# Layer 0 of a compressed interaction network: single fp32 matmuls for the three-way split, freed buffers, and changes at both ends of the kernel

### What is the reference?

```python
def _cin_layer(x0, xi, W):
    Wr = W.reshape(F0_, Fi, Fn)                       # F0_ = 64; Fi = 64, 128, 128; Fn = 128
    return jnp.einsum('bid,bjd,ijn->bnd', x0, xi, Wr)
...
h = x                                                 # x: 512 x 64 x 16
for W in (W0, W1, W2):
    h = _cin_layer(x, h, W)
    outs.append(h)
z = jnp.sum(jnp.concatenate(outs, axis=1), axis=-1)   # 512 x 384
h = jnp.concatenate([z, dense_ctx], axis=1)           # 512 x 400
h = jnp.maximum(h @ W_top1 + b_top1, 0.0)
h = jnp.maximum(h @ W_top2 + b_top2, 0.0)
y = h @ W_top3
```

### What was edited?

`SPLIT` and all that belongs to it are gone: every contraction of layer 0 is a single fp32 matmul. Gone with it are 23 ACT copies z_hi, 23 DVE subtractions z_lo, the one w0_hi copy and the w0_lo subtraction. The freed memory holds 12 z buffers in place of 9 and 6 tmp buffers in place of 4. The first selected rows go to four PSUM banks, all eight matmul instructions in one go, and are copied out in halves; two warm-up matmuls are dropped. Slots 12 and 14 of tile 5 turn from P to Q. In the last tile the fold is spread over three slots beginning one earlier, and DVE writes h1_hi itself instead of ACT. Group 2's transpose, the loads of w2 and those of the top network move in their slots.

```diff
-WARMUP = 9
+WARMUP = 7
-ZBUFS = 9
-ZHBUFS = 4
-SPLIT = [
-    [], [], [16],
-    [9, 10, 11, 12, 13, 14, 15, 16],
-    [0, 2, 3, 6, 7, 8, 9, 10, 11, 12, 13, 14, 15, 16],
-]
+ZBUFS = 12
...
-TMPS = 4
+TMPS = 6
...
-    "FDPDPVPDPDPDPDPD",
+    "FDPDPVPDPDPDQDQD",
...
-HEAD = [None, 5, 1, 5, 0]
+HEAD = [None, 4, 1, 5, 0]
-XT_AT = [None, 3, 1, 5, 0]
+XT_AT = [None, 3, 0, 5, 0]
-W2_SLOT, W2_STEP, W2_LATE = 34, 4, 6
-TOP_SLOT, TOP_STEP = 98, 4
+W2_SLOT, W2_STEP, W2_LATE = 24, 5, 7
+TOP_SLOT, TOP_STEP = 101, 3
...
+        xa_first, xb_first = [gx[:, 0:F], small[:, 0:F]], [yq[:, 1, 0:F], yq[:, 2, 0:F]]
...
-            act.wait_ge(selected, 3)
-            copy(xa[:, 0, 0:P], xa_out, base_act)
+            for h in range(2):
+                act.wait_ge(selected, 1 + h)
+                copy(xa[:, 0, h * F:(h + 1) * F], xa_first[h], base_act)
...
-            dve.wait_ge(selected, 4)
-            nc.vector.tensor_copy(xb[:, 0, 0:P], xb_out).then_inc(base_dve, 1)
+            for h in range(2):
+                dve.wait_ge(selected, 3 + h)
+                nc.vector.tensor_copy(xb[:, 0, h * F:(h + 1) * F], xb_first[h]).then_inc(base_dve, 1)
...
# fold_last: step 0 needs the D quads before NARROW - 2, step 1 those before NARROW - 1
-                    dve.wait_ge(acc_half, 2 * ACC_INDEX[NARROW - 1])
+                    dve.wait_ge(acc_half, 2 * (ACC_INDEX[NARROW - 3] + 1))
...
-                    dve.wait_ge(acc_half, 2 * (ACC_INDEX[NARROW - 1] + 1))
+                    dve.wait_ge(acc_half, 2 * (ACC_INDEX[NARROW - 2] + 1))
...
+                    nc.vector.tensor_tensor(h1_hi[:, t % 2, :], acc[:, 0:N], acc[:, N:2 * N], ALU.add).then_inc(h1_hi_ready, 1)
                     nc.vector.tensor_tensor(h1[:, t % 2, :], acc[:, 0:N], acc[:, N:2 * N], ALU.add).then_inc(fold, 1)
...
-                if s == NARROW - 2:
-                    fold_last(0)
-                if s == NARROW - 1:
-                    fold_last(1)
-                    fold_last(2)
+                if NARROW - 3 <= s < NARROW:
+                    fold_last(s - NARROW + 3)
...
-                        if s == STEP_SLOT[g][j] and j - LO_LAG in SPLIT[g]:
-                            z_low(g, j - LO_LAG)
...
# contract
-                if n in SPLIT[g]:
-                    i = SPLIT_INDEX[g, n]
-                    pe.wait_ge(z_lo_ready, i + 1)
-                    if i == 0:
-                        pe.wait_ge(w0_lo_ready, 1)
-                    hi, lo = z_hi[:, i % ZHBUFS, 0:WIDTH[g]], z_lo[:, i % ZHBUFS, 0:WIDTH[g]]
-                    nc.tensor.matmul(out, w0_hi[:, n, :], hi, start=first, stop=False)
-                    nc.tensor.matmul(out, w0_lo[:, n, :], hi, start=False, stop=False)
-                    nc.tensor.matmul(out, w0_hi[:, n, :], lo, start=False, stop=last).then_inc(z_used, 1)
-                else:
-                    wait_product(pe, g, n)
-                    nc.tensor.matmul(out, w0[:, n, :], z[:, zi % ZBUFS, 0:WIDTH[g]], start=first, stop=last).then_inc(z_used, 1)
+                wait_product(pe, g, n)
+                nc.tensor.matmul(out, w0[:, n, :], z[:, zi % ZBUFS, 0:WIDTH[g]], start=first, stop=last).then_inc(z_used, 1)
```

More of the change, by code:

```diff
@@ L51 @@
 NT0 = BLOCK // 2 + 1
-WARMUP = 9
+WARMUP = 7
 TURN_LEAD = 2
 TURNED = [1, 2, 3, 4, 8, 12, 16]
-ZBUFS = 9
-ZHBUFS = 4
-SPLIT = [
-    [],
-    [],
-    [16],
-    [9, 10, 11, 12, 13, 14, 15, 16],
-    [0, 2, 3, 6, 7, 8, 9, 10, 11, 12, 13, 14, 15, 16],
-]
+ZBUFS = 12
 POOL_PRODUCTS = [[] for _ in GROUPS]
-SPLITS = [(g, n) for g in range(NG) for n in SPLIT[g]]
-SPLIT_INDEX = {gn: e for e, gn in enumerate(SPLITS)}
 Z_INDEX = {}
@@ L117, in spread @@
     return [first + j * (last - first) // (STEPS - 1) for j in range(STEPS)]
-LO_LAG, L0_LAG = 2, 5
+L0_LAG = 5
 STEPS = NT0 + L0_LAG
-HEAD = [None, 5, 1, 5, 0]
+HEAD = [None, 4, 1, 5, 0]
 TAIL = [None, 5, 5, 5, 5]
@@ L131 @@
         POOL_PRODUCTS_AT.setdefault(STEP_SLOT[g][n] - POOL_LEAD, []).append((g, n))
-W0_HI_SLOT, W0_LO_SLOT = 22, 25
 HALVES = 5
 HALVES_SLOT = [None] + [GROUPS[g][0] * QUADS - HALVES for g in range(1, NG)]
-XT_AT = [None, 3, 1, 5, 0]
+XT_AT = [None, 3, 0, 5, 0]
 XT_SLOT = [None] + [GROUPS[g - 1][0] * QUADS + XT_AT[g] for g in range(1, NG)]
@@ L240, in tower @@
         w0 = sb("w0", [P, NT0, N])
-        w0_hi = sb("w0_hi", [P, NT0, N], F32R)
-        w0_lo = sb("w0_lo", [P, NT0, N], F32R)
         w1_hi = sb("w1_hi", [P, F * N], F32R)
@@ L247, in tower @@
         z = sb("z", [P, ZBUFS, WIDE])
-        z_hi = sb("z_hi", [P, ZHBUFS, WIDE], F32R)
-        z_lo = sb("z_lo", [P, ZHBUFS, WIDE], F32R)
         h0_hi = sb("h0_hi", [P, 2, WIDE], F32R)
@@ L286, in tower @@
         w0_sum = [sem("w0_sum0"), sem("w0_sum1"), sem("w0_sum2")]
-        w0_hi_ready = sem("w0_hi_ready")
-        w0_lo_ready = sem("w0_lo_ready")
         w1_in = [sem(f"w1_in{c}") for c in range(CHUNKS)]
@@ L303, in tower @@
         z_used = sem("z_used")
-        z_hi_ready = sem("z_hi_ready")
-        z_lo_ready = sem("z_lo_ready")
         h0_whole_ready = sem("h0_whole_ready")
@@ L412, in wait_base @@
             if g == 0:
-                engine.wait_ge(base_act, 1)
-                engine.wait_ge(base_dve, 1)
+                engine.wait_ge(base_act, 2)
+                engine.wait_ge(base_dve, 2)
             elif g == 1:
@@ L518, in pool_sum_quad @@
                 pool.wait_ge(act_quad, ACT_INDEX[k] + 1)
+                pool.wait_ge(pool_add[0], 16 * adds_by(k // QUADS + 1, 0))
                 if SUM_INDEX[k] > 0:
@@ L572, in x_out @@
                 copy(xs_hi[:, tiles, :], xs[:, tiles, :], xs_hi_ready)
-            def z_high(g, n):
-                i = SPLIT_INDEX[g, n]
[L576 to L580, removed]
             def scale(k):
@@ L658, in _ @@
                     copy(xb[:, 1, 0:P], xb_out, base1_act)
[L659 to L662, removed]
                 for g in range(1, NG):
@@ L672, in _ @@
                 for g in range(1, NG):
-                    for j in range(STEPS):
-                        if s == STEP_SLOT[g][j] and j in SPLIT[g]:
-                            z_high(g, j)
                     if s == HALVES_SLOT[g]:
@@ L683, in _ @@
             copy(h2part[:, 0, :], l2_out[0], h2part_ready)
-            h1_high(TILES - 1)
             act.wait_ge(g_ready, TILES)
@@ L731, in product @@
                     turn(g, n + TURN_LEAD)
[L733 to L738, removed]
             def low(g):
@@ L771, in accumulate @@
                     return
-                if k == NARROW - 1:
-                    dve.wait_ge(fold, 4 * t + 1)
+                if NARROW - 2 <= k < NARROW:
+                    dve.wait_ge(fold, 4 * t + 3 - (NARROW - k))
                 if k == FIRST_D[t]:
@@ L839, in fold_last @@
                     dve.wait_ge(fold, 4 * t + 2)
+                    dve.wait_ge(acc_half, 2 * (ACC_INDEX[NARROW - 1] + 1))
                     nc.vector.tensor_tensor(acc[:, 0:2 * N], acc[:, 0:2 * N], acc[:, 2 * N:4 * N], ALU.add).then_inc(fold, 1)
@@ L864, in _ @@
                         w1_low(c)
-                if s == W0_LO_SLOT:
-                    dve.wait_ge(w0_hi_ready, 1)
-                    nc.vector.tensor_tensor(w0_lo[:], w0[:], w0_hi[:].bitcast(F32), ALU.subtract).then_inc(w0_lo_ready, 1)
                 if ROLE[s] == "D":
@@ L890, in _ @@
             fold_last(3)
+            dve.wait_ge(fold, 4 * TILES)
             h1_low(TILES - 1)
@@ L914, in select_rows @@
                 pe.wait_ge(looked_up[g], 16 * LOOKUPS[g])
+                if g == 0:
+                    for outs, select in ((xa_first, select_a), (xb_first, select_b)):
+                        for h in range(2):
+                            rows = slice(h * F, (h + 1) * F)
+                            nc.tensor.matmul(outs[h], select[rows, :], raw_cols(g, rows), start=True, stop=True).then_inc(selected, 1)
+                    return
                 for h in range(2):
@@ L924, in turn_x @@
                 if g == 0:
-                    pe.wait_ge(base_act, 1)
+                    pe.wait_ge(base_act, 2)
                     nc.tensor.transpose(xt0, xa[0:F, 0, 0:P], ident[0:F, 0:F]).then_inc(xt_ready, 1)
```

### What does the profiler show before the change?

The page is one execution under the profiler, slowest core; times in us unless marked ns, Lnnn a source line. Parts: engine busy times, 40 slices in busy tenths (PEclk is TensorE's granted clock), DMA queues, the critical chain, the costliest instruction groups (busy, mean ns, idle before and its releaser), DMA issues.

```text
span 186.6 us, 3419 instructions; the slowest of 8 cores (181.9 to 186.6 us)
## 1 busy us (share of the span) xinstructions
PE 167.6 (90%) x986; PEld 122.3 (66%) x986; DVE 141.2 (76%) x453; ACT 113.3 (61%) x384; POOL 99.0 (53%) x110
## 2 busy tenths in 40 slices
PE   6969998997987898899899979999999499999895
PEld 3439554684865676577787855668787277766694
DVE  1139559989899665999999959999973991959602
ACT  2130679979385497646996856769887326970201
POOL 3870488979785288899236131711366453591000
PEclk9996999999999999999999999999999855999999
DMA  5899971883758888885689795782996851300000
GB/s 120 202 270 301 288 208 8 138 152 60 127 95 132 147 150 175 150 173 116 135 139 220 163 192 88 151 165 69 181 188 109 214 124 56 60 4 0 0 4 4
DMA packets 17767, 24.60 MB, mean 132 GB/s; under 512 B 3347, under 2 KB 9812, under 8 KB 17748
## 3 DMA queue, kind: packets, MB, share of 16 engines
q0 software_dynamic: 7216, 11.54, 38.0%
q1 hardware_dynamic: 10532, 12.84, 24.0%
HBM read 12.31 MB, written 0.00 MB: 66 GB/s over the span
## 4 chain that ended last, share of the span: by engine, by line
DMA 28%; PE 25%; issue 14%; DVE 13%; POOL 10%; ACT 7%; SPq 1%; DVEq 0%; POOLq 0%; ACTq 0%
DMA acc_p<-tmp 26%; POOL raw L485 7%; DVE acc_d L788 5%; PE l0bank L956 5%; PE yq L997 5%; PE yq L998 4%; PE yq L999 4%; ACT tmp L605 3%; PE l0bank L1004 3%; DMA ident<-eye_dram 3%; POOL acc_p L512 2%; DVE z L408 2%; DVE acc_d L767 1%; DVE z_lo L737 1%; PE gx L1035 1%
## 5 line engine op out<-in xcount | busy, mean ns | idle before, releaser
L605 ACT ACTIVATE tmp<-yq,xs 128x128 f32<-128x128 f32 x228 | 63.8, 387 | 18.7 <-DMA acc_p<-tmp 15.3
L512 POOL DMA_DIRECT2D acc_p<-tmp x43 | 39.1, 910 | 50.3 <-ACT tmp L605 29.1
L997 PE MATMUL yq<-w_hi,h_hi 128*128 128x512 f32 x117 | 52.8, 452 | 4.9 <-DVE acc_d L788 3.4
L788 DVE SCALAR_TENSOR_TENSOR acc_d<-yq,xs,acc_d 128x128 f32<-128x128 f32 x180 | 49.9, 344 | 6.0 <-PE yq L999 3.7
L998 PE MATMUL yq<-w_lo,h_hi 128*128 128x512 f32 x117 | 47.3, 404 | 0.0
L999 PE MATMUL yq<-w_hi,h_lo 128*128 128x512 f32 x117 | 47.2, 403 | 0.0
L485 POOL DMA_INDIRECT raw<-tables_dram,idx x32 | 35.5, 1109 | 15.2 <-issue 7.2
L997 PEld LDWEIGHTS yq<-w_hi,h_hi 128*128 128x128 f32 x117 | 22.9, 195 | 12.8 <-DVE acc_d L788 5.5
L956 PE MATMUL l0bank<-z,w 128*128 128x128 f32 (+1 forms) x124 | 27.1, 348 | 4.5 <-issue 2.1
L956 PEld LDWEIGHTS l0bank<-z,w 128*128 128x128 f32 x124 | 20.7, 207 | 11.0 <-issue 4.9
L999 PEld LDWEIGHTS yq<-w_hi,h_lo 128*128 128x128 f32 x117 | 22.8, 195 | 5.3
(11 more groups left out here) (122 smaller groups left out, 216.4 us busy)
## 6 DMA issues: line engine op xcount, KB each, us to landing
acc_p<-tmp POOLq DMA_DIRECT2D x43, 256.0 KB
w_sb<-w_dram SPq DMA_DIRECT2D x8, 512.0 KB, 6.3
w_sb<-w_dram SPq DMA_DIRECT2D x16, 256.0 KB
gbuf<-w0b_dram SPq DMA_DIRECT2D x3, 320.0 KB
w<-w0a_dram SPq DMA_DIRECT2D x2, 384.0 KB
w<-wt_dram SPq DMA_DIRECT2D x3, 256.0 KB
raw<-tables_dram,idx POOLq DMA_INDIRECT x32
z<-wt_dram SPq DMA_DIRECT2D x2, 256.0 KB
```

The costliest lines, as they stand in the source:

```text
L512: nc.gpsimd.dma_start(acc_p[:, t % 2, chain, :], tmp[:, TMP_INDEX[k] % TMPS, :], accum_op=ALU.add).then_inc(pool_add[chain], 16)
L605: ins = nc.scalar.activation(out[:, m * N:(m + 1) * N], yq[:, k % YBANKS, m * N:(m + 1) * N], ACT.Copy, scale=xs[:, t, i:i + 1])
L788: ins = nc.vector.scalar_tensor_tensor(out=acc[:, cols], in0=yq[:, k % YBANKS, cols], scalar=xs[:, t, i:i + 1], in1=acc[:, cols], op0=ALU. ...
L997: nc.tensor.matmul(bank, h0_hi[:, g % 2, lhs], w1_hi[:, rhs], start=True, stop=False)
```

### What were the times without the change?

| what | value |
|---|---|
| time, median of 3 runs | 189.13 us (188.48 to 189.34) |
| the profiled execution's own time | 188.58 us |
| its span, slowest core (core 1) | 186.6 us |
| spans of the 8 cores | 181.9 to 186.6 us |
| granted TensorE clock of the cores | 0.963 (core 1) to 1.000 |
| busy: PE, DVE, ACT, POOL | 167.6, 141.2, 113.3, 99.0 us |
| the three split matmuls (L951 to L953), mean of one | 0.325, 0.282, 0.282 us |
| w0_lo (L867), once | 2.42 us on DVE |
| longest wait of POOL's accumulating DMA for the DMA before | 3.5 us |

### What was predicted before the run?

The prediction took VectorE to bound the kernel from 80 to 139 us. Gains of 3.5 us there, 1 us at tile 5 and 0.7 us at each end made 5.9 us, 5.3 kept: 183.8 us, 80% range 180.8 to 187.3 us.

### Did it help?

New time over old: 0.9651, so faster.

The changed kernel takes 182.25 us (median of 4 runs, 180.76 to 182.78) against 188.81 us for the kernel before (4 runs, 187.39 to 189.34): ratio 0.9651, 95% interval 0.9571 to 0.9732. That is 6.6 us faster, inside the predicted range of 180.8 to 187.3 us. The profiled execution took 181.92 us; its cores span 174.0 to 180.1 us at clocks of 0.969 to 0.981.

What follows compares the result with a forecast made beforehand.

Steps and rivals of the forecast that it cites:

- The kernel is held by VectorE between 80 and 139 us: From 80 to 139 us: VectorE, busy 55.8 of 59 us, is the limit; dropping 23 subtractions frees some 7.5 us.
- ScalarE is not the limit: In the same stretch: taking 23 copies and w0_hi from ScalarE was given no gain, as it was not the limit.
- TensorE pays 2 us for longer contractions, becomes the limit, and 3.5 us of 7.5 reach the end: From 80 to 139 us: single contractions add some 2 us on TensorE, so 3.5 us of VectorE's freed 7.5 are gained.
- 1 us for the accumulating DMA at tile 5: After tile 5: Q quads and six tmp buffers shorten the chain behind VectorE's 2.90 us wait, counted as 1 us gained.
- 0.7 us from the start: At the first selection: fewer warm-up matmuls and four banks let it start earlier, a gain of 0.7 us.
- 0.7 us from the last fold: At the last tile: the fold moves into VectorE's idle time and h1_hi skips ScalarE, a gain of 0.7 us.
- The way to the other side: Idler TensorE lowers one core's clock 10 us more, longer fp32 contractions limit: 191 us; slower by over 0.5%, chance 0.06.

### Why was the prediction right in its time and wrong in its reason?

**Main cause.** The kernel before lost its time in ScalarE's queue. Splitting a contraction into three matmuls put a copy of each product, z_hi, on ScalarE. Its queue works in order, and the copy waited there for VectorE's product (11.4 us of waits on the slowest core before), so the PSUM banks behind it were scaled late: ScalarE came to a filled bank 1.6 to 2.8 us after TensorE had filled it, and 0.1 to 0.4 us after it without the copies. At tile 5 the late banks' accumulating DMAs, three in a row of 3.5 to 4.9 us, then ended late, VectorE's fold waited 2.90 us for the last, and TensorE ran out of free banks for 2.4 us. With the split taken out alone, and nothing else of the change, the kernel took 182.4 us, as the whole change does (182.25 us). With only the 23 copies of ScalarE put back into that kernel, it took 185.8 us, a ratio of 0.989 to the kernel before, and 3.6 of the 6.5 us that TensorE had won between slots 47 and 111 were lost again. VectorE's subtractions chained behind the copies cost 1.7 us more of this stretch, though alone they cost 0.6. Two things stay open. Whether it is the copies' 9.8 us of work or the waits in front of them was not separated: the experiment put both back. And the way from the late banks to TensorE was followed at tile 5 alone; for the 2 us that the copies cost before slot 95 it is not shown.

**"The kernel is held by VectorE between 80 and 139 us": wrong.** This was the step that failed. VectorE was busy 55.8 of 59 us, and I took that share for the limit. With 23 subtractions of the same size put back, VectorE was busy 58.05 of these 59 us and the kernel kept its gain (181.7 us, ratio 0.966). The load cost 0.6 us of TensorE's stretch. VectorE may fall behind TensorE by five banks; with the load it took 3.1 us more from tile 1's h1 to tile 4's (50.9 for 47.8 us), and TensorE did not wait for it. The Trainium skill, in Perfetto Trace Analysis, Identifying the Most-Contended Engine, says that among VectorE, ScalarE and GpSimd occupancy finds the most-contended engine, to be optimized first. Here the measurement differs: the relief that paid was on ScalarE, busy 13 to 16 us in each of these stretches of 19 to 20 us, less than VectorE's 18 to 20.

**"ScalarE is not the limit": true of its busy time, wrong in its use.** Its queue was on the path, with a busy share of 74% (43.9 of 59 us).

**"TensorE pays 2 us for longer contractions, becomes the limit, and 3.5 us of 7.5 reach the end": size and sign of the trade right, source wrong.** A single contraction holds TensorE for 0.43 us and the three for about 0.34 us. The Trainium skill, in FP8 and Floating Point Precision, TensorE Precision Notes, counts four passes for true fp32. If each of the three matmuls is one pass, which is my estimate, that makes 4 to 3, and the measured 0.43 to 0.34 is 1.26 to 1, so the trace about agrees. TensorE did become the limit: with single contractions alone nothing else stands in the chain of waits from 115 to 145 us on the core looked at, and six of the eight cores need the same 49.2 us from slot 47 to 95, in that kernel and in the changed one. From slot 47 to 95 TensorE took 2.9 us less with single contractions (52.1 to 49.2 us), in spite of the longer matmuls. So this term was 2.9 us for my 3.5, by another cause.

**"1 us for the accumulating DMA at tile 5": mis-sized.** The prediction counted 1 us for a wait of VectorE of 2.90 us before tile 5's fold. The 16 slots after 95 fell from 15.9 to 12.3 us, 3.6 us, and on cores at full clock too. I had read the slow clock of one core as the wait's price, and counted little because the other cores did not show it; the wait itself and its DMA chain were on all of them. Everything but the single contractions shortens the stretch to 13.7 us, the single contractions alone to 12.3 us, and both together to 12.3 us, so the gains overlap: the two halves of the change bring 4 us and 6.0 to 8.5 us alone (6.0 against the kernel before on other chips, 8.5 against its one comparable run on the same chip), and 6.6 us together.

**"0.7 us from the start": right at the start, nothing at the end.** Layer 1 begins 1.1 us earlier (19.5 for 20.6 us). But the last accumulating DMA of tile 1 lands as before: the addition for which VectorE waits there begins at 74.1 us in place of 74.0 (medians over the cores). So VectorE's longest wait at that fold is 4.4 to 6.5 us, where it was 0.3 to 2.0 us, and by slot 47 TensorE is 1.0 us later than before, at 83.2 us. The start is not to blame, and neither is this wait: with single contractions alone, the old start and a wait of 1.2 to 2.6 us, TensorE passes slot 47 at 83.3 us too. With the moved w2 loads put back it passes at 83.4 us. What sets this time stays open; the stream of POOL's work and the accumulating DMAs is a guess that no run tested. The wait itself goes in part with the larger buffers: with 4 tmp and 9 z buffers in the changed kernel it is 2.4 to 3.8 us.

**"0.7 us from the last fold": about 0.1 to 0.5 us.** From slot 111 to the end the shortest core takes 31.2 us before, 31.1 us with the whole change and 30.7 us with everything but the single contractions. The granted clock counts for more there than the fold: in the changed kernel four cores at 0.99 to 1.00 take 31.1 us, and four at 0.94 to 0.95 take 32.7 to 32.8 us.

**The way to the other side** (191 us, if an idler TensorE lets the clock fall for 10 us more on one core) came in small and on all cores. From 70 to 80 us, around TensorE's wait in tile 1, the mean clock is 0.83 on seven cores and 0.89 on the eighth, where the kernel before and single contractions alone have 1.00 on all; over the whole span the cores have 0.969 to 0.981 after 0.963 to 1.000 before. It cost nothing that can be seen at slot 47 (83.2 us, against 83.3 with single contractions alone), and from 150 to 160 us the slowest core has a clock of 1.00 where the slowest core before had 0.59.

The total was close because errors balanced, which is luck: for the 3.5 us of the contractions 2.9 came, for the 1 us of the wait at tile 5 3.6 came, and in place of 1.4 us from the two ends a few tenths came at the last fold and 1 us was lost before slot 47. These are medians over the cores, and the time is that of the slowest core, so they need not add up to the 6.6 us.

### What carries over to other kernels?

A busy share near 100% does not make an engine the limit while there are buffers between it and the engine that it serves; put the load back alone and see whether time moves. Small work that waits for another engine, placed in the queue of an engine with time to spare, delays what stands behind it (here 23 copies with their waits cost more than half of the gain), and where that feeds a serial chain of DMAs the delay shows up later: here the late quads were scaled at 127 us and TensorE stood still until 145. Two changes that shorten the same wait do not add; test each alone before their sum is counted.

### What did the runs show of the hardware that had not been expected?

VectorE at 58.05 of 59 us of busy time held TensorE up by only 0.6 us over 64 slots. With the 23 copies in ScalarE's queue it came to a filled bank 1.4 to 3.0 us late (averages over 16 slots), and 0.1 to 0.4 us late without them, in the five traces of either kind. Accumulating DMAs of 256 KB on the chains of waits took 3.3 to 7.1 us each, with medians of 3.8 to 3.9 us. One at tile 1's fold on core 5 took 6.35 us right behind four loads of w2 issued from 66.3 to 70.0 us, where the kernel before had 4.20 us with two issued from 67.6 to 70.3 us; with the loads at their old slots VectorE's wait there was shorter and the stretch was not.
